# Two graph layers at 2048 nodes: clips and weight levels moved from GpSimd to VectorE, new order of start-up loads and of later blocks

**Profile.** One profiled execution on the slowest core, in us unless ns is written; L12 is line 12 of the kernel. 1 busy time (PEld: TensorE's weight loads), 2 busy tenths in 40 slices (PEclk: granted clock), 3 DMA queues, 4 the chain that ended last, 5 costly groups with the idle time before them and its releaser, 6 DMA issues.

```text
span 536.9 us, 6704 instructions
## 1 busy us (share of the span) xinstructions
PE 520.3 (97%) x2603; PEld 273.3 (51%) x2603; DVE 313.3 (58%) x466; ACT 195.6 (36%) x361; POOL 113.9 (21%) x194
## 2 busy tenths in 40 slices
PE   6899999999899999999999999999999999999996
PEld 6687756556465444444444444444444444444444
DVE  5698687786995684889888978852022211121122
ACT  3488786876875234224324223311011010001000
POOL 3997101425335745000000000000011010010001
PEclk8999999999999999999999999999999999999999
DMA  8900272948724652432332323203012112112111
GB/s 321 382 2 2 78 275 62 372 155 284 244 100 152 242 176 79 137 106 91 118 101 96 116 81 117 97 21 118 0 59 100 39 40 78 40 39 72 47 40 39
DMA packets 27239, 63.34 MB, mean 118 GB/s; under 512 B 2632, under 2 KB 2888, under 8 KB 27080
## 3 DMA queue, kind: packets, MB, share of 16 engines
q1 hardware_dynamic: 24528, 54.93, 29.9%
q0 software_dynamic: 2240, 7.34, 3.5%
q10 hardware_dynamic: 440, 0.66, 0.3%
HBM read 50.33 MB, written 11.53 MB: 115 GB/s over the span
## 4 chain that ended last, share of the span: by engine, by line
PE 87%; DVE 4%; POOL 3%; DMA 3%; issue 1%; ACT 1%; ACTq 0%; SPq 0%; POOLq 0%; DVEq 0%
PE ps L1114 31%; PE ps L1091 31%; PE ps L1021 16%; PE ps L977 5%; PE ps L994 4%; DMA nat<-in_adj_dram 2%; DVE rmax L677 2%; POOL at_hi L347 1%; PE ps L960 1%; DMA par<-in_L_gnn_act_alpha_dram 1%; POOL at_hi L356 1%; DVE at_lo L709 0%; POOL at_lo L362 0%; DVE lnb L729 0%; ACT bb L483 0%
## 5 line engine op out<-in xcount | busy, mean ns | idle before, releaser
L1091 PE MATMUL ps<-nat,bb 128*128 128x512 f16 x768 | 165.9, 379 | 0.0
L1091 PEld LDWEIGHTS ps<-nat,bb 128*128 128x128 f16 x768 | 75.1, 98 | 90.6
L729 DVE SCALAR_TENSOR_TENSOR lnb<-ps,c,lnb 128x512 f32<-128x512 f32 x31 | 23.1, 747 | 132.3 <-PE ps L1114 130.2
L1021 PE MATMUL ps<-q_u,at_hi 128*128 128x512 f16 x256 | 97.0, 379 | 0.0
L1021 PE MATMUL ps<-q_u,at_lo 128*128 128x512 f16 x256 | 97.0, 379 | 0.0
L472 ACT ACTIVATE x1t<-lnb,rv 128x512 f32<-128x512 f32 x31 | 25.2, 811 | 177.2 <-POOL rv L389 177.2
L504 ACT ACTIVATE bb<-sa,dk 128x512 f16<-128x512 f32 x64 | 44.2, 717 | 102.7 <-DVE sa L745 70.8
L1114 PE MATMUL ps<-q_u,at_hi 128*128 128x512 f16 (+2 forms) x272 | 76.7, 366 | 0.0
L1114 PE MATMUL ps<-nat,at_hi 128*128 128x512 f16 (+2 forms) x272 | 76.7, 366 | 0.0
L761 DVE SCALAR_TENSOR_TENSOR bb<-sa,dk,bb 128x512 f16<-128x512 f32 x64 | 47.3, 764 | 31.0 <-ACT bb L504 30.9
L382 POOL TENSOR_TENSOR rv<-mv,cst 128x1 f32<-128x1 f32 x15 | 2.8, 189 | 292.3 <-DVE mv L734 292.3
(11 more groups left out here) (107 smaller groups left out, 497.5 us busy)
## 6 DMA issues: line engine op xcount, KB each, us to landing
nat<-in_adj_dram SPq DMA_DIRECT2D x32, 512.0 KB, 8.9
sa<-in_adj_dram SPq DMA_DIRECT2D x32, 512.0 KB, 3.6
lnb<-in_x_dram SPq DMA_DIRECT2D x16, 256.0 KB, 3.6
x_scratch<-x1t POOLq DMA_DIRECT2D x16, 256.0 KB, 2.8
lnb<-x_scratch SPq DMA_DIRECT2D x16, 256.0 KB, 2.7
out_dram<-x1t SPq DMA_DIRECT2D x15, 256.0 KB, 2.1
at_hi<-in_x_dram SPq DMA_DIRECT2D x3, 1024.0 KB, 13.6
z_scratch<-bb POOLq DMA_DIRECT2D x12, 256.0 KB, 5.8
```

The lines of the kernel that those rows point to most:

```text
L1021: mm = nc.tensor.matmul(ps[:, m % J, :], a[:, k, m * P:(m + 1) * P], q_sb[:, k, :], start=(k == 0 and a is at_hi), stop=(k == NB - 1 and a ...
L1091: mm = nc.tensor.matmul(ps[:, u_bank(i), :], bb[:, n % 2, a, kk, j * P:(j + 1) * P], z[:, k, t, :], start=(k == 0 and a + t == 0), stop=(k ...
```

**Old kernel.**

| what | value |
|---|---|
| time, median of 3 (lowest, highest) | 540.2 us (539.57, 540.57) |
| the profiled execution: own time, span | 538.71 us, 536.9 us |
| PE busy | 520.3 us (97%) |
| DVE busy | 313.3 us (58%) |
| ACT busy | 195.6 us (36%) |
| POOL busy | 113.9 us (21%) |
| mean granted TensorE clock, 0 to 10 us, 10 to 15 us, after that | 0.91, 0.50, 0.99 to 1.00 |

**Task.**

```python
w_norm = (weight - mean(weight)) / std(weight, ddof=1)
weight_q = quant(w_norm, wgt_alpha, 3 bits)             # clip to [-1, 1], 7 levels
xq = round(minimum(x / act_alpha, 1) * 15) / 15 * act_alpha
support = relu(xq @ weight_q)
support_q = round(minimum(support / act_alpha2, 1) * 15) / 15 * act_alpha2
x = layernorm(x + adj @ support_q)
a = (adj + adj.T) * 0.5 + eye(2048)
dinv = sum(a, axis=1) ** -0.5
y = adj @ (dinv[:, None] * a * dinv[None, :]) @ x
out = layernorm(x + y)
```

**Change tried.** The parameters are loaded ahead of everything on ScalarE's queue, and all four weight blocks on SyncE's queue. VectorE makes 1/alpha between the second and third weight statistics instead of after them. All x clips and the level step of weight block 2 go to VectorE, with one instruction for two x blocks from block 2 on. TensorE gets 45 instead of 32 transposes of the identity ahead of the first x block, in other places. ScalarE runs all of `at_high(1, ...)` before `x1_out(0)`, and some `moments`, `x1_out`, `sum_rows` and `row_max` calls change places. The spread of group 2 moves from step 27 to 29 of group 1's product, that of group 3 from step 17 to 23 of group 2's.

```diff
         @block.sync
-            for c in range(FC // 2):
+            for c in range(FC):
                 sp.dma_start(wr[:, c, :], w_v[:, c, :]).then_inc(ld_w[c], 16)
...
         @block.gpsimd
-            def clips(b):
-
-                return b > 1 and (b == 2 or b % 2 == 1)
-
-            def clip_x(b):
-...
-                nc.gpsimd.tensor_scalar(xr[:, b, :], xr[:, b, :], pinv[:, ALPHA_A:ALPHA_A + 1], 1.0, ALU.mult,
-                                        ALU.min).then_inc(x_clip_pool, 1)
-
             def levels(b):
 
-                if clips(b):
-                    pool.wait_ge(x_clip_pool, sum(clips(i) for i in range(b + 1)))
-                else:
-                    pool.wait_ge(x_clip, sum(not clips(i) for i in range(b + 1)))
+                pool.wait_ge(x_clip, b + 1)
                 nc.gpsimd.tensor_scalar(xr[:, b, :], xr[:, b, :], BITS_A, MAGIC, ALU.mult, ALU.add).then_inc(x_int, 1)
 
-            levels(0)
-            levels(1)
-            clip_x(2)
-            pool.wait_ge(w_top, 3)
-            nc.gpsimd.tensor_scalar(wr[:, 2, :], wr[:, 2, :], -BITS_W, MAGIC, ALU.max, ALU.add).then_inc(w_level_pool, 1)
-            levels(2)
-            clip_x(3)
-            levels(3)
-            clip_x(5)
-            levels(4)
-            levels(5)
+            for b in range(6):
+                levels(b)
             for b in range(NB):
-                if b + 6 < NB and clips(b + 6):
-                    clip_x(b + 6)
                 pool.wait_ge(clip_done, b + 1)
...
         @block.scalar
-            for c in range(FC // 2, FC):
-                act.dma_start(wr[:, c, :], w_v[:, c, :]).then_inc(ld_w[c], 16)
             act.wait_ge(par_zero, 1)
             for i, a in enumerate((sf, wgt_alpha, act_alpha, act_alpha2)):
...
-            at_high(1, 0, 1, 2, 3, 4, 5, 6, 7)
+            at_high(1, *range(NB))
+
             x1_out(0)
-            at_high(1, 8, 9, 10, 11)
+            sum_rows(2, 0, 0)
+            sum_rows(2, 1, 0)
             x1_out(1)
-            at_high(1, 12, 13, 14, 15)
-
-            for j in range(J):
-                sum_rows(2, j, 0)
+            sum_rows(2, 2, 0)
+            sum_rows(2, 3, 0)
+            sum_rows(2, 0, 1)
+            sum_rows(2, 1, 1)
             x1_out(2)
-            for j in range(J):
-                sum_rows(2, j, 1)
-            at_high(2, 0, 1, 2, 3, 4, 5)
+            sum_rows(2, 2, 1)
+            sum_rows(2, 3, 1)
+            at_high(2, 0, 1, 2, 3, 4, 5, 6)
             x1_out(3)
-            at_high(2, 6, 7, 8)
+            at_high(2, 7, 8, 9, 10, 11)
             x1_out(4)
-            at_high(2, 9, 10, 11, 12)
+            at_high(2, 12, 13, 14, 15)
             x1_out(5)
-            at_high(2, 13, 14, 15)
...
         @block.vector
             for c in range(FC):
+                if c == FC // 2:
+                    dve.wait_ge(par_all, 1)
+                    nc.vector.tensor_scalar(parb[:, :], ps[:, TB + 1, 0:4], 1.0, None, ALU.mult).then_inc(par_step, 1)
+                    dve.wait_ge(par_step, 1)
+                    nc.vector.reciprocal(pinv[:, :], parb[:, :]).then_inc(par_step, 1)
                 dve.wait_ge(ld_w[c], 16)
                 nc.vector.bn_stats(wbn[:, c, :], wr[:, c, :]).then_inc(w_stat, 1)
...
+            def clip_x(b, blocks):
...
+                v = xr[:, b:b + blocks, :]
+                nc.vector.tensor_scalar(v, v, pinv[:, ALPHA_A:ALPHA_A + 1], 1.0, ALU.mult,
+                                        ALU.min).then_inc(x_clip, blocks)
...
             level_w(1)
             scale_w(2)
             x_lo(0)
+            level_w(2)
             scale_w(3)
             level_w(3)
             x_lo(1)
+            clip_x(2, 2)
             factors()
-            clip_x(4)
             x_lo(2)
+            clip_x(4, 2)
             for b in range(NB):
                 if b >= 1:
                     clip(b - 1)
                 if b % 2 == 1 and b + 5 < NB:
-                    clip_x(b + 5)
+                    clip_x(b + 5, 2)
...
             moments(0)
-            at_low(1, 5, 6, 7)
+            at_low(1, 5, 6, 7, 8, 9, 10, 11)
             moments(1)
-            at_low(1, 8, 9, 10, 11, 12, 13, 14, 15)
-
+            at_low(1, 12, 13, 14, 15)
+
+            for j in range(J):
+                row_max(2, j, 0)
             moments(2)
-            for h in range(2):
-                for j in range(J):
-                    row_max(2, j, h)
+            for j in range(J):
+                row_max(2, j, 1)
             largest(2)
...
             moments(5)
-            at_low(2, 9, 10, 11)
-            row_max(3, 0, 0)
-            at_low(2, 12, 13)
-            row_max(3, 1, 0)
-            at_low(2, 14, 15)
-
-            row_max(3, 2, 0)
-            row_max(3, 3, 0)
+            at_low(2, 9, 10, 11, 12, 13, 14, 15)
+
+            for j in range(J):
+                row_max(3, j, 0)
             moments(6)
...
         @block.tensor
-            keep_warm(17)
+            keep_warm(12)
 
             pe.wait_ge(ones_done, 1)
             pe.wait_ge(ld_par, 64)
             nc.tensor.matmul(ps[:, TB + 1, 0:4], ones, par[:, :], start=True, stop=True).then_inc(par_all, 1)
+            keep_warm(17)
             pe.wait_ge(w_mom, 1)
             nc.tensor.matmul(ps[:, TB + 3, 0:1], ones, wst[:, 0:1], start=True, stop=True).then_inc(w_tot, 1)
+            keep_warm(4)
             pe.wait_ge(w_step, 3)
             nc.tensor.matmul(ps[:, TB + 2, 0:1], ones, wst[:, 2:3], start=True, stop=True).then_inc(w_tot, 1)
-            keep_warm(15)
+            keep_warm(12)
...
-            group(1, places([20, 23, 27, 30, 33, 35, 38, 40, 42, 45, 47, 49, 51, 53, 55, 57]))
-            group(2, places([9, 12, 17, 20, 23, 26, 28, 31, 33, 36, 38, 41, 43, 46, 48, 51]))
+            group(1, places([20, 24, 29, 32, 35, 37, 40, 42, 44, 46, 48, 50, 52, 54, 56, 58]))
+            group(2, places([12, 17, 23, 26, 29, 31, 33, 36, 38, 40, 43, 45, 47, 50, 52, 54]))
```

More of the change, by code:

```diff
@@ L139, in build @@
         w_level = sem("w_level")
-        w_level_pool = sem("w_level_pool")
         wi_done = sem("wi_done")
         x_clip = sem("x_clip")
-        x_clip_pool = sem("x_clip_pool")
         x_int = sem("x_int")
@@ L438, in weight_int @@
             def weight_int(c):
[L440 to L443, removed]
+                act.wait_ge(w_level, c + 1)
                 nc.scalar.activation(wi[:, c, :], wr[:, c, :], ACT.Copy, bias=-MAGIC).then_inc(wi_done, 1)
@@ L615, in _ @@
             nc.vector.bn_aggr(wst[:, 0:2], wbn[:, :, :].rearrange("p c s -> p (c s)")).then_inc(w_mom, 1)
[L617 to L625, removed]
+            def clip_x(b, blocks):
+                for g, (first, _) in enumerate(LOADS):
+                    if first == b:
                         dve.wait_ge(ld_x[g], 16)
-                nc.vector.tensor_scalar(xr[:, b, :], xr[:, b, :], pinv[:, ALPHA_A:ALPHA_A + 1], 1.0, ALU.mult,
-                                        ALU.min).then_inc(x_clip, 1)
+                v = xr[:, b:b + blocks, :]
+                nc.vector.tensor_scalar(v, v, pinv[:, ALPHA_A:ALPHA_A + 1], 1.0, ALU.mult,
+                                        ALU.min).then_inc(x_clip, blocks)
             dve.wait_ge(w_tot, 1)
@@ L635, in _ @@
             dve.wait_ge(par_step, 2)
-            clip_x(0)
+            clip_x(0, 1)
             dve.wait_ge(w_tot, 2)
             nc.vector.tensor_scalar(wst[:, 5:6], ps[:, TB + 2, 0:1], WN / (WN - 1.0) / P, None, ALU.mult).then_inc(w_step, 1)
-            clip_x(1)
+            clip_x(1, 1)
             def factors():
```

**Outcome.** Faster: a run takes 1.0% less time than it did.

The kernel after takes 534.22 us (median of 4, 533.94 to 534.66), the kernel before 539.88 us in the same comparison (538.74 to 540.57). The ratio is 0.9898, with a 95% interval of 0.9879 to 0.9917: 5.66 us, or 1.0%, faster. The profiled execution after took 534.4 us with a span of 532.5 us, against 538.71 and 536.9 us before, so the two traces account for 4.3 to 4.4 us. The profiled execution before, 538.71 us, was no longer than the fastest of the four timed ones; what the longer ones may have had is taken up in the last experiment.

The account below looks back on a forecast made before the run. TensorE, busy 97% of the span, was taken to set the time, so only its idle time could go: 1.2 us at the start plus 1.2 and 2.2 us ahead of two spreads, 4.6 us, giving 535.6 us, range 533.0 to 538.2 us.

Parts of the forecast that it names:

- The forecast of 4.6 us: Whole kernel: TensorE idle time given back, 1.2 + 1.2 + 2.2 us, none of it lost later.
- The start: Stage 1: moving x clips off GpSimd cuts TensorE's 2.4 us of waits for rounded x blocks; 1.2 us gained.
- the 17 transposes between the parameter sum and the weight mean: Stage 1: with weight statistics still last, a reason why earlier parameters help little; no separate gain counted.
- For group 2: Ahead of group 2's spread: TensorE's 1.19 us wait goes, without the normalised block's delay and with the spread two steps later.
- For group 3: Ahead of group 3's spread: six steps, 2.6 us of other work, against a 2.51 us wait; 2.2 us gained.
- Nothing of this is paid back: Group 3 and second layer: they start with slack, so the savings stay in full; loss counted as nothing.
- The feared way to a slower end: Stage 1: VectorE delays first spread and low parts 4 us or more, transposes weight mean 1 us: 541.5 us; slower 0.05.

Follow-up runs that it names:

- the last experiment: Kernel before with only the x clips and weight block 2's level step moved from GpSimd to VectorE; 538.13 us, ratio 0.9969.
- the new start alone: Kernel before with only the new loads, parameters, clips, weight level 2 and warming transposes, later orders and spread places kept; 538.06 us, ratio 0.9984.

**Why the prediction was right, and where its terms were off.**

The prediction said 535.6 us, in a range of 533.0 to 538.2 us, and faster with a chance of 0.87; measured were 534.22 us against 539.88 us. Main cause, as the runs show it: TensorE hardly waits any more for the spread, the matmul that hands the largest entry of the next group of adj to all partitions. Ahead of the spreads of groups 2 and 3 it was idle for 1.36 and 2.68 us before, for 0 and 0.70 us after. Moving the spreads of groups 2 and 3 to later steps, alone, took 3.0 us off the median (ratio 0.9948, interval 0.9931 to 0.9966); reordering the blocks on ScalarE and VectorE, alone, gave a ratio of 0.9967; both together gave 0.9926; the new start alone, 0.9984 with an interval that includes 1.

The forecast of 4.6 us came close to the 4.4 us between the two traces partly by luck: group 2 gave 0.8 us more than was counted, and 0.55 us that the prediction put at nothing were paid back.

- The start was to give 1.2 us, since VectorE clips an x block in 0.90 us or less and GpSimd in 2.00 us. The first product of the first layer came 0.97 us earlier, with the new start alone 1.2 us, and with the clips moved alone 0.89 us; executions of one start differ by up to 0.57 us there. The step was right. The change took eight x clips off GpSimd, where the prediction says seven at one place and eight at another. Two blocks in one instruction cost 0.74 us. The third x block came 1.26 us later where 0.7 us was estimated, the fifth 0.92 us earlier where 1 to 2 us were.
- The prediction named the 17 transposes between the parameter sum and the weight mean, but saw in them only a reason to expect little, and a risk. They did delay the mean: it was summed at 9.03 us though its input was ready at 7.39 us. With 6 transposes in their place it was summed at 7.40 us, and the first product came 1.09 us earlier, 2.06 us ahead of the kernel before. That price belongs to the execution: with the new start alone, and all 17 transposes, the mean was summed at 8.12 us and the third x block turned as early as with 6 of them, 17.46 against 17.50 us. By time, the kernels with 17 and with 6 have the same ratio, 0.9898.
- For group 2, a wait of 1.19 us was to vanish, because the high parts no longer stand behind a normalised block and the spread comes two steps later. It vanished. The order alone removed it; the places alone left 0.50 us. The term was too small: near 95 us TensorE also lost 0.59 us in the last turned blocks of group 1, which the table of waits does not list. The order alone removed that too; there the high part behind ScalarE's normalised block and VectorE's own `moments` end together at 93.6 us, so which of the two held it up is not separated. And the wait itself is 1.36 us when counted from starts.
- For group 3, 2.2 us were to be gained from 2.51 us. The trace shows 2.68 us before and 0.70 us after, 1.98 us gained. The reason given, six steps of other work ahead of the spread while the loads come hardly later, holds (the last load let VectorE go on at 142.06 us against 144.35 us, 2.3 us earlier, with TensorE 2.9 us ahead by then): with the lists of steps alone 0.26 us was left, with the order alone 1.93 us. What is left in the kernel after is a load, for which VectorE waits 0.97 us.
- "Nothing of this is paid back, as groups 3 and the second layer start with slack" was wrong. TensorE reached the second layer 4.93 us earlier, but the normalised last block, which ScalarE must write before it writes the next block of the second layer's matrix, starts at 207.91 us against 211.22 us before, only 3.3 us earlier. TensorE used up its lead and waits at 211.33 us, which gives back some 0.55 us. The wait is listed with 0.39 us there, with 0.95 us where the orders and the places were changed and the start was not, and with 0.98 us with 6 warming transposes.
- The prediction counted a wait by its own length only. A stretch at half clock can follow it: in a profiled execution with the clips moved alone, TensorE was idle for 2.55 us ahead of the spread of group 3, the granted clock then was 0.50 from 146 to 148 us, and the matmuls behind it lost another 1.7 us. It does not follow always: behind 2.68 us in the kernel before and 3.22 us with the new start alone the clock stayed at 1.00. On one chip the 24 executions of the kernel before fell into two groups of 12, 537.50 to 538.80 us and 539.50 to 541.08 us, and with the spread in its new place all 8 lay within 1.1 us. Such stretches would explain this, and how the medians can differ by 5.66 us where the two traces differ by 4.4 us, but it is not shown: the longer group has a mean granted clock of 0.9935 there and the other 0.9962, while on another chip the longer executions had the higher one, 0.995 against 0.993.
- The feared way to a slower end, VectorE falling behind in stage 1 with the added clips, did not come: VectorE was busy 313.4 us in all against 313.3 us, and TensorE's wait for the first spread's result, 0.7 us, did not change.

The Trainium skill, page "TensorE: Matmul & The Clock Gate", section "HAM oscillation — how this bites in real kernels", describes a kernel in which waits for data let TensorE's clock fall, so that the work behind each wait starts slowly. The trace with the clips moved alone agrees, with 0.50 from 146 to 148 us behind the idle time; the trace of the kernel before, with as long a wait and a clock of 1.00, shows that it does not happen in every execution. The same page, in "What's actually happening", calls the warm-up at the start of a kernel run-variable. The traces agree: with the same start, 17 warming transposes took 3.66 us in the execution of the kernel after and 2.95 us in that of the start alone.

**What to carry to other kernels.**

A wait of the bottleneck engine for a result of another chain can be filled by moving the step that needs the result: two lists of step numbers were worth 3.0 us here, more than all that was moved between engines. Look at what stands in the in-order list of the bottleneck engine ahead of a small matmul on the critical chain, since 17 warming transposes there held back a matmul whose input was ready by 1.64 us in one execution and 0.93 us in another. Compare more than one execution before a difference of a few tenths at one point of a trace is put down to an edit: kernels with the same start differed by 0.57 us. And check what the next stage needs before counting a saving in full, as a lead over another engine's chain may be used up there.

**What the runs showed of the hardware.**

- An idle stretch of 2.55 us of TensorE was followed by a granted clock of 0.50 in one execution of one kernel, while 2.68 and 3.22 us in executions of two others left it at 1.00. Such an event cost 1.7 us, on top of the wait. In stage 1 a wait of 2.06 us was followed by 0.50 from 18 to 21 us in one execution, and one of 2.04 us at the same place in another left it at 1.00.
- The granted clock's row does not show the slow first transposes: in the kernel after it reads 1.00 from 0 to 9 us, and 17 transposes took 3.66 us from start to start, 0.215 us each, while later ones took 0.109 us. Their distances have to be read for that.
- On GpSimd an instruction on a block took three times as long with a minimum or a maximum in it, with a factor from memory or without. A clip of 128 x 512 numbers (times a factor from memory, minimum with 1) took 2.00 us, and times 15 plus a constant, with both numbers as constants, 0.62 us. The level step of a weight block (maximum with one constant, plus another) has no factor from memory either, and took 1.94 us on as many numbers. On VectorE a clip of twice the size took 0.74 us. From the kernel before:

```profile
14.57 1.94 POOL L362 TENSOR_SCALAR at_lo<-at_lo 128x512 f32<-128x512 f32 x1
16.59 0.62 POOL L356 TENSOR_SCALAR at_hi<-at_hi 128x512 f32<-128x512 f32 x1
```
